# Attention over sequences, with its projections among its blocks, and routing of the experts in two rounds

## What was changed

In the cross-attention VectorE takes, after the residual of each sequence, the statistics of the next phase's input norm, and GpSimd the inverse root one chunk later; the query mask, the copy of the turned outputs, the values' bias on VectorE and the keys' copy on ScalarE change places. In the attention over sequences only the first half of queries and keys and one block of values are projected ahead of the blocks; the rest is projected among the first blocks. GpSimd adds the output bias to `env.y` in the meantime. The output projection, the residual and the first norm move into the experts' phase, the norm as two fused operations (subtract and gain, then scale and shift). Each sequence's rows are turned as soon as they are normed, and routing runs in two rounds, sequences 0 to 5 and 6 to 7; running counts are summed by TensorE instead of VectorE. Scatters begin with the first round's tokens, and the rows are read back as experts 0 to 1 and 2 to 7. At the end, gathers wait only for the residual that used their slot's semaphore, the inverse roots are taken in groups of 4, 3 and 1, and the scaled rows overwrite the gathered ones.

```diff
+            def next_rstd(b):
+                pool.wait_ge(env.s_next_var, b + 1)
+                pool.tensor_tensor(env.next_mv[:, b, 3:4], env.next_mv[:, b, 2:3], env.minus_half[0:T, 0:1], ALU.pow)\
+                    .then_inc(env.s_next_rstd, 1)
...
+                    if c == 1 and b >= 1:
+                        next_rstd(b - 1)
+            next_rstd(B - 1)
...
+                    if c == 2 and n < B:
+                        keep_kT(n)
                     exponential(b, c, 0)
                     exponential(b, c, 1)
-                    if n < B:
-                        if c == 0:
-                            keep_xT(n)
-                            keep_cT01(n)
-                        if c == 2:
-                            keep_kT(n)
+                    if c == 0 and n < B:
+                        keep_xT(n)
+                        keep_cT01(n)
...
+                dve.wait_ge(s_res, b + 1)
+                dve.bn_stats(env.next_stats[:, b, :], env.x[:, b, :]).then_inc(env.s_next_stats, 1)
+                dve.wait_ge(env.s_next_stats, 2 * b + 1)
+                dve.bn_aggr(env.next_mv[:, b, 0:2], env.next_stats[:, b, :]).then_inc(env.s_next_stats, 1)
+                dve.wait_ge(env.s_next_stats, 2 * b + 2)
+                dve.tensor_scalar(env.next_mv[:, b, 2:3], env.next_mv[:, b, 1:2], EPS, None, ALU.add)\
+                    .then_inc(env.s_next_var, 1)
...
-                    if n < B and c == 2:
-                        mask_queries(n)
+                    if c == 1 and b >= 1:
+                        keep_oT(b - 1)
                     if step(b, c) >= 1:
                         sums(*divmod(step(b, c) - 1, NT))
+                    if c == 1 and n < B:
+                        mask_queries(n)
                     if c == 1 and n + 1 < B:
                         normalise(n + 1)
-                    if c == 1 and b >= 1:
-                        keep_oT(b - 1)
+                    if c == 2 and n < B:
+                        add_bias(n)
                     if c == 2 and b >= 1:
                         add(b - 1)
-                    if c == 2 and n < B:
-                        add_bias(n)
...
         names = [("xT", b) for b in range(B)]
-        names += [("qkT", m, n) for n in range(2) for m in range(4)]
-        names += [("v", u) for u in range(BL)]
+
+        names += [("qkT", m, 0) for m in range(4)] + [("v", 0)]
         for u in range(BL + 4):
-            names += [("S", u, 0), ("S", u, 1)] * (u < BL) + [("PT", u - 2)] * (0 <= u - 2 < BL)
+            names += [("qkT", 3, 1)] * (u == 3) + [("v", u + 1)] * (3 <= u < BL - 1)
+            names += [("S", u, 0), ("S", u, 1)] * (u < BL) + [("v", u + 1), ("qkT", u, 1)] * (u < 3)
+            names += [("PT", u - 2)] * (0 <= u - 2 < BL)
             names += [("O", u - 3)] * (0 <= u - 3 < BL) + [("oT", u - 4)] * (u >= 4)
-        names += [("out", b) for b in range(B)]
...
-            pool.wait_ge(s_var0, 1)
-            pool.tensor_tensor(mv0[:, :, 3], mv0[:, :, 2], env.minus_half[0:T, 0:B], ALU.pow).then_inc(s_rstd0, 1)
-            rstd_by_sequence(pool, env, mv, s_var, s_rstd)
+            pool.wait_ge(ahead.loaded, ahead.all)
+            for b in range(B):
+                ring.wait_read(pool, ("xT", b), 0)
+                pool.tensor_tensor(env.y[:, b, :], env.y[:, b, :], bo[:], ALU.add)
...
-            norm_columns(dve, mv0, stats0, lambda k: env.x[:, k, :], B, T, s_stats0, s_var0, 1.0, EPS)
-            dve.wait_ge(s_rstd0, 1)
             for b in range(B):
-                dve.tensor_scalar(env.y[:, b, :], env.x[:, b, :], mv0[:, b, 0:1], mv0[:, b, 3:4],
+                dve.wait_ge(env.s_next_rstd, b + 1)
+                dve.tensor_scalar(env.y[:, b, :], env.x[:, b, :], env.next_mv[:, b, 0:1], env.next_mv[:, b, 3:4],
                                   ALU.subtract, ALU.mult).then_inc(s_in, 1)
...
+            for m in range(4):
+                queries_or_keys(m, 0)
+            values(0)
+            for m in range(4):
+                ring.wait_read(pe, ("qkT", m, 0), 0)
             for u in range(BL + 4):
+                if u == 3:
+                    queries_or_keys(3, 1)
+                if 3 <= u < BL - 1:
+                    values(u + 1)
+                if u == 3:
+                    for m in range(4):
+                        ring.wait_read(pe, ("qkT", m, 1), 0)
                 if u < BL:
...
+                if u < 3:
+                    values(u + 1)
+                    queries_or_keys(u, 1)
...
-            def add_bias(b):
-                src = ring.wait_full(dve, ("out", b), 0)
...
-                              s_z, s_g, s_y)
...
+        ROUNDS = [range(0, 6), range(6, B)]
+        ROWS = [range(0, 2), range(2, E)]
+
+        names = [("out", b) for b in range(B)]
+        names += [("yT", 0), ("yT", 1), ("logits", 0)] + [("yT", b) for b in range(2, 6)]
+
+        names += [("yT", 6), ("loc", 0), ("loc", 1), ("logits", 1), ("yT", 7)]
+        names += [("dT", e) for e in range(2)]
...
+            def inverse_roots(lo, hi):
+                pool.wait_ge(s_var, hi)
+                pool.tensor_tensor(mv[:, lo:hi, 3], mv[:, lo:hi, 2], env.minus_half[0:T, 0:hi - lo], ALU.pow)\
+                    .then_inc(s_rstd, hi - lo)
+
+            def scatter(b):
+                pool.wait_ge(s_row, 1 if b in ROUNDS[0] else 2)
+                pool.wait_ge(s_y, b + 1)
                 pool.indirect_dma_start(env.slots, bass.IndirectOffsetOnAxis(ap=row[0:T, b:b + 1], axis=0),
                                         env.y[:, b, :], None).then_inc(s_rows_out, 16)
+
+            def gather(b):
+                pool.indirect_dma_start(rows[:, b, :], None, env.slots,
+                                        bass.IndirectOffsetOnAxis(ap=row[0:T, b:b + 1], axis=0))\
+                    .then_inc(s_gathered[b % 3], 16)
+
+            for b in range(B - 1):
+                inverse_roots(b, b + 1)
+            scatter(0)
+            scatter(1)
+            inverse_roots(B - 1, B)
+            for b in range(2, B):
+                scatter(b)
             for b in range(B):
                 pool.tensor_tensor(env.x[:, b, :], env.x[:, b, :], be2[:], ALU.add)
             pool.wait_ge(stored, 16 * E)
             for e in range(E):
                 ring.wait_read(pool, ("dT", e), 0)
-
-            def gather(b):
-                pool.indirect_dma_start(rows[:, b, :], None, env.slots,
-                                        bass.IndirectOffsetOnAxis(ap=row[0:T, b:b + 1], axis=0))\
-                    .then_inc(s_gathered[b % 3], 16)
-
-            for b in range(3):
+            for b in range(B):
+                if b >= 3:
+                    pool.wait_ge(s_res, B + b - 2)
                 gather(b)
-            for b in range(B):
-                if b + 3 < B:
-                    pool.wait_ge(s_res, B + b + 1)
-                    gather(b + 3)
-                pool.wait_ge(s_var, B + b + 1)
-                pool.tensor_tensor(mv[:, b, 3:4], mv[:, b, 2:3], env.minus_half[0:T, 0:1], ALU.pow)\
-                    .then_inc(s_rstd, 1)
+                if b == 6:
+                    inverse_roots(B, B + 4)
+            inverse_roots(B + 4, B + 7)
+            inverse_roots(B + 7, B + 8)
...
             act.wait_ge(s_rows_out, 16 * B)
-            for i in range(2):
-                act.dma_start(rows[:, 4 * i:4 * i + 4, :],
-                              env.slots[4 * i * CAP:4 * (i + 1) * CAP, :].rearrange("(e p) d -> p e d", p=CAP))\
-                    .then_inc(s_rows_in, 16)
+            for i, group in enumerate(ROWS):
+                lo, hi = group[0], group[-1] + 1
+                act.dma_start(rows[:, lo:hi, :], env.slots[lo * CAP:hi * CAP, :].rearrange("(e p) d -> p e d", p=CAP))\
+                    .then_inc(s_rows_in[i], 16)
...
+            def statistics(n, y, gamma, to):
+
+                dve.wait_ge(s_res, n + 1)
+                dve.bn_stats(stats[:, n, :], y).then_inc(s_stats, 1)
+                dve.wait_ge(s_stats, 2 * n + 1)
+                dve.bn_aggr(mv[:, n, 0:2], stats[:, n, :]).then_inc(s_stats, 1)
+                dve.wait_ge(s_stats, 2 * n + 2)
+                dve.tensor_scalar(mv[:, n, 2:3], mv[:, n, 1:2], EPS, None, ALU.add).then_inc(s_var, 1)
+                dve.scalar_tensor_tensor(to, y, mv[:, n, 0:1], gamma, ALU.subtract, ALU.mult).then_inc(s_z, 1)
+
+            def scaled(n, out, src, shift):
+                dve.wait_ge(s_rstd, n + 1)
+                dve.wait_ge(s_z, n + 1)
+                return dve.scalar_tensor_tensor(out, src, mv[:, n, 3:4], shift, ALU.mult, ALU.add)
+
+            def add_attention(b):
+                src = ring.wait_full(dve, ("out", b), 0)
+                dve.tensor_tensor(env.y[:, b, :], env.y[:, b, :], src[0:T, 0:D], ALU.add)\
+                    .then_inc(ring.free(("out", b)), 1)
+                ring.wait_read(dve, ("out", b), 0)
+                dve.sem_inc(s_res, 1)
+
+            def finish_first(b):
```

(163 more changed lines are left out.)

168 lines of the change are left out of this document (38 added, 130 removed).

## The program it belongs to

```python
# x: [8, 112, 256]
x = x + _L1_xattn_ref(_layernorm(x), ctx_1024, ctx_1024, ...)
x = x + _L1_ffn_ref(_layernorm(x), ...)

def _mha(x, w, b, ow, ob):              # L = 8 sequences, N = 112 positions: attention runs over the 8
    q, k, v = jnp.split(x @ w.T + b, 3, axis=-1)
    q, k, v = (rh(q), rh(k), rh(v))     # 4 heads of 64, [N, H, L, HD]
    attn = jax.nn.softmax(jnp.einsum('nhld,nhmd->nhlm', q, k) / np.sqrt(HD), axis=-1)
    o = jnp.einsum('nhlm,nhmd->nhld', attn, v).transpose(2, 0, 1, 3).reshape(L, N, D)
    return o @ ow.T + ob

def _moe(x, wg, w1, b1, w2, b2):        # 8 experts, hidden 1024, capacity 112 tokens each
    gates = jax.nn.softmax(xf @ wg, axis=-1)
    idx = jnp.argmax(gates, axis=-1)
    loc = jnp.sum((jnp.cumsum(mask1, 0) - 1.0) * mask1, -1)     # place in the expert, over all 896 tokens
    keep = loc < cap
    disp = jnp.zeros((E * cap, D)).at[slot].set(xf, mode='drop')
    h = jnp.einsum('ecd,edf->ecf', disp.reshape(E, cap, D), w1) + b1[:, None, :]
    y = jnp.einsum('ecf,efd->ecd', h, w2) + b2[:, None, :]
    return jnp.where(keep[:, None], gate_val[:, None] * y[slot], 0.0)

y1 = _ln(x + _mha(x, ...), ln1_g, ln1_b)
y2 = _ln(y1 + _moe(y1, ...), ln2_g, ln2_b)
```

## Where the time went without the edit

| what | value |
|---|---|
| median of 3 runs | 1398.18 us |
| profiled execution | 1394.17 us, span 1392.3 us, mean granted TensorE clock 0.895 |
| TensorE busy | 1153.5 us (83%) |
| VectorE busy | 843.7 us (61%) |
| ScalarE busy | 608.7 us (44%) |
| GpSimd busy | 254.2 us (18%) |

### One profiled run, no edit

The page is one execution under the profiler, slowest core; times in us unless marked ns, Lnnn a source line. Parts: engine busy times, 40 slices in busy tenths (PEclk is TensorE's granted clock), DMA queues, the critical chain, the costliest instruction groups (busy, mean ns, idle before and its releaser), DMA issues. The chain is left out here.

```text
span 1392.3 us, 27669 instructions
## 1 busy us (share of the span) xinstructions
PE 1153.5 (83%) x10966; PEld 815.5 (59%) x10966; DVE 843.7 (61%) x2165; ACT 608.7 (44%) x1837; POOL 254.2 (18%) x287
## 2 busy tenths in 40 slices
PE   6999968799999999999996898849877776784492
PEld 3666544466666666566675887837655454463492
DVE  3665646576766767676775683357776676266125
ACT  2444424354545554554543542235675676230000
POOL 2222203222222212122201000020211111101303
PEclk9999979899999999999997898755999998776696
DMA  5500000000000000000003210012110000750222
GB/s 200 173 0 1 1 1 0 1 1 1 1 1 1 1 1 1 1 1 1 1 2 137 87 64 2 4 49 79 54 49 1 1 2 1 258 201 0 55 76 63
DMA packets 32508, 54.86 MB, mean 39 GB/s; under 512 B 3232, under 2 KB 27293, under 8 KB 31373
## 3 DMA queue, kind: packets, MB, share of 16 engines
q1 hardware_dynamic: 30684, 50.34, 10.7%
q0 software_dynamic: 768, 1.84, 0.4%
q10 hardware_dynamic: 928, 0.92, 0.3%
HBM read 48.50 MB, written 4.59 MB: 38 GB/s over the span
## 5 line engine op out<-in xcount | busy, mean ns | idle before, releaser
L676 POOL TENSOR_TENSOR cross_rms<-cross_rms,minus_half 125x16 f32<-125x16 f32 (+1 forms) x40 | 116.1, 2901 | 379.9 <-DVE cross_rms L849 379.9
L888 PE MATMUL psum<-cross_w_kv,cross_xT 128*125 128x512 f32 x384 | 172.9, 594 | 0.0
L710 ACT ACTIVATE cross_P<-cross_P,cross_row_min 112x487 f32<-112x487 f32 x128 | 88.6, 693 | 108.1 <-DVE cross_row_min L804 107.9
L888 PEld LDWEIGHTS psum<-cross_w_kv,cross_xT 128*125 128x125 f32 x384 | 68.4, 188 | 70.5 <-issue 70.5
L820 DVE TENSOR_TENSOR cross_kn<-cross_kn,cross_rms 125x512 f32<-125x512 f32 (+1 forms) x80 | 51.7, 688 | 79.4 <-POOL cross_rms L676 79.4
L446 PE MATMUL psum<-rope_w_qkv,rope_xT 128*112 128x512 f32 x192 | 89.9, 606 | 0.9 <-ACT rope_xT L334 0.9
L1838 ACT ACTIVATE over_P<-psum,over_minus_max 125x112 f32<-125x112 f32 x256 | 86.8, 376 | 0.0
L908 PEld LDWEIGHTS psum<-cross_kT,cross_qT 64*112 64x112 f32 x1024 | 59.5, 175 | 41.6 <-issue 39.4
L842 DVE COPY cross_kn<-psum 125x512 f32<-125x512 f32 (+1 forms) x80 | 54.3, 688 | 43.0 <-ACT cross_squares L734 43.0
L804 DVE CUSTOM_DVE_ANT_0 cross_P<-psum,cross_mask_bias 112x487 f32<-112x487 f32 x128 | 79.4, 656 | 0.3 <-issue 0.3
L1888 DVE TENSOR_REDUCE over_max<-psum 125x4 f32<-125x448 f32 x96 | 55.1, 616 | 36.7 <-PE psum L2021 36.7
(11 more groups left out here) (326 smaller groups left out, 2422.9 us busy)
## 6 DMA issues: line engine op xcount, KB each, us to landing
moe_w<-in_w SPq DMA_DIRECT2D x10, 1024.0 KB, 12.7
moe_more_w<-in_w SPq DMA_DIRECT2D x6, 1024.0 KB, 13.4
rope_w_qkv<-in_L_attn_w_qkv SPq DMA_DIRECT2D x3, 1024.0 KB, 7.4
cross_ctx<-in_ctx SPq DMA_DIRECT2D x1, 3000.0 KB
over_ctx<-in_ctx SPq DMA_DIRECT2D x1, 3000.0 KB
cross_w_kv<-in_L_xattn_Wkv SPq DMA_DIRECT2D x1, 2048.0 KB
kron_b_up_then_router<-in_B_up SPq DMA_DIRECT2D x1, 2048.0 KB, 9.4
kron_a_up_then_a_down<-in_A_up SPq DMA_DIRECT2D x1, 2048.0 KB, 14.5
```

Of the source, the lines that this page charges most:

```text
L676: pool.tensor_tensor(ssq[0:n, m, 1, :], ssq[0:n, m, 0, :], env.minus_half[0:n, 0:H], ALU.pow).then_inc(s_rms, 1)
L710: act.activation(P[u % 4][:], P[u % 4][:], ACT.Exp, bias=low[:, u:u + 1], scale=-1.0, accum_out=sums[:, u:u + 1]).then_inc(s_exp, 1)
L888: last = pe.matmul(out[0:n, :], turned(m, seq)[:, k, 0:n], w[:, k, j * 512:(j + 1) * 512], start=k == 0, stop=k == KC - 1)
```

## Expected

Each stage had its own limit: no full engine in cross-attention, TensorE in the blocks, a serial chain largely on VectorE in routing. Gains of 12, 4, 4, 12, 1.5 and 0.5 us, 34 us off 1398.18, gave 1365 us, range 1351 to 1380.

## On the chip

New time over old: 0.9596, so faster.

The changed kernel takes 1346.42 us (median of 4 runs, 1340.38 to 1350.37) against 1402.61 us for the kernel before in the same comparison: a ratio of 0.9596, interval 0.952 to 0.9672. It gained some 56 us, where I had forecast 34 and a range that ended at 1351. The profiled execution took 1349.53 us with a span of 1347.7 us and a mean granted TensorE clock of 0.901.

The account below looks back on a forecast made before the run.

Parts of the forecast that it names:

- The cross-attention's order: Cross-attention, where no engine is full: reordered copies, mask and bias net 1.7 us for each of seven sequences, 12 us.
- a bank freed sooner: Cross-attention: turned outputs copied earlier free the keys' bank about 0.9 us sooner.
- a query mask that falls into a wait: Cross-attention: the query mask, 0.8 us of VectorE, falls into its wait for the third chunk's scores.
- new statistics: Cross-attention: the next norm's statistics add a cost of about 0.8 us per sequence.
- the values' bias: Cross-attention: taken ahead of the residual so that the next scores start sooner; no size of its own.
- The statistics moved ahead: Between cross-attention and next stage: the 5.2 us delay of the first scaling shrinks to some 1.5 us, gain 4 us.
- The projections among the blocks: Attention over sequences: TensorE is the limit, largely at the lower clock; mixing gains 4 us of 6 us idle time.
- strongest way to a slower kernel: Interleaved projections at half clock cost 12 us, statistics 6 us in full: 1405 us; slower by over 1%: 0.04.
- Routing: Output projection to scatters' landing: 48 us becomes about 36 us as early routing and scatters overlap, gain 12 us.
- The read back: Experts' input: the first two experts' rows no longer wait for all 5.01 us of the read, gain 1.5 us.
- last norm: End of the kernel: the last norm keeps VectorE's work and gains 0.5 us.

## Looking back

### Why the prediction was right in direction and too small in size

The kernel became faster, as forecast, by 56 us in the median instead of 34 us, and the measured 1346 us lies below the range of 1351 to 1380 us.

**The cross-attention's order was the mis-sized term, and it is the main cause of the measured gain.** The prediction gave the moves inside the cross-attention a net of 1.7 us for each of seven sequences, 12 us. Of its terms only three had a size: 0.9 us for a bank freed sooner, 0.8 us for a query mask that falls into a wait, less 0.8 us of new statistics. These come to 0.9 us, so that the other 0.8 us stood for the values' bias, taken earlier, to which no size was given. No run took that move alone. The mask with the turned outputs left 157.1 us and all four moves 150.6 us, and 5.7 of these 6.5 us are the keys' copy, so the bias is worth about 1 us for the whole stage, an estimate from these three stages. The stage from the first scores to the last residual fell from 175.6 to 153.3 us, 22.3 us. With the new order alone in the kernel before, it took 150.6 us and the kernel ran at 0.978 of the time before; with the order undone in the changed kernel it took 180.7 us. So the order is worth 27 us in the changed kernel, of 51.5 us that the stages from the first scores on gained.

What the price left out is a loop between two engines. Per sequence TensorE waited twice on VectorE: 2.76 us for the query mask, ahead of the value projection, and 0.9 to 2.4 us for the copy of the turned outputs, ahead of the keys' projection. Behind both stand scores for which VectorE waits in turn. Over the stage TensorE's two waits fell from 27.7 to 4.4 us, VectorE's wait for scores from 36.7 to 18.9 us, and the value products from 461 to 380 ns each. What TensorE now waits for most ahead of scores is ScalarE's exponentials, 16.1 us against 10.0 before. The prediction also took the period from one pair of rows, 21.4 us. Other sequences of the same trace took 23.1 us: there the value projection ran partly at half clock, 4.54 us instead of 2.85, so that the kernel before had more to lose per sequence than was counted.

**The moves can't be added up one by one, as I did.** The mask's move alone gained nothing: the kernel took 1.0026 of the time before (0.9985 to 1.0067), with a stage of 182.3 us in its profile. With the turned outputs copied ahead of the sums as well, the kernel took 0.985 and the stage 157.1 us. The mask's move alone pushes the wait to the other projection: TensorE stood 3.11 us for the outputs' bank, the keys' projection took 4.45 us in that sequence where it takes 2.76 us at full clock, and VectorE stood 5.58 us. Only the two together shorten both waits.

**The keys' copy on ScalarE was missing from the sum.** Put back alone it made the stage 5.7 us longer (159.0 us). In the kernel before ScalarE stood 4.24 us ahead of the third chunk's exponentials, room enough for a copy of 1.05 us. With the copy behind the first exponentials and the mask moved, TensorE stood 8.4 us for it over the stage.

**The statistics moved ahead came out as forecast.** The gap between the last residual and the first scaling fell from 5.5 to 1.9 us, against 4 us in the sum. Their cost in the stage ahead was 2.7 us (153.3 less 150.6) where the prediction counted 0.8 us per sequence. VectorE was busy 5.1 us longer there (119.7 to 124.8 us), so about half of it fell into its waits.

**The projections among the blocks were undersized.** I took 4 us, holding that TensorE bounds the blocks and that mixing moves work. The stretch from the first scaling to the output projection fell by 8.2 us, and with the projections put back ahead of the blocks it was 9.3 us longer, 56.5 us. The step that failed is that I took TensorE's half clock in the blocks as given. With the projections ahead, TensorE stood 2.17 us after the first block's scores, its clock fell to half there, and four transposes took 1.11 us where they take 0.66 us at full clock. The blocks took 29.8 us at a mean granted clock of 0.71. With projections among the blocks its longest wait there was 1.05 us, the granted clock was 1.00, and the blocks took 31.9 us. So 40 projection products were taken in for 2.1 us. The prediction's strongest way to a slower kernel, half clock in the mixed projections, didn't occur. The Trainium skill, page "TensorE: Matmul & The Clock Gate", section "HAM oscillation — how this bites in real kernels", describes a loop whose waits, there on DMA, put the clock back again and again, so that each next group of products starts at the low rate. The traces here agree only in part. A wait of 2.17 us on ScalarE came before the fall, but the clock then stayed at half from 1198 to 1215 us, through some 10 us of products with hardly a wait between them. And projections among the blocks don't make full clock certain: with the query mask put back in the changed kernel the blocks held the same projections and had a granted clock of 0.87.

**Routing: the total was close, partly by luck.** Forecast 12 us, measured 14.0 us from the output projection to the landed scatters. The forecast took 48 us for the stretch before, but that ends where the last scatter is issued; with its landing of 2.54 us the same rows give 50.7 us. For the stretch after it took 36 us, while the steps that had a size (16.8 us of norm, 5 and 4 us of routing, 2.5 us of scatters) add up to 28 us; the measured 36.7 us is near the total and doesn't confirm the steps. The prediction expected the two rounds to hide scatters behind the last sequences. With a single round the stretch took 39.9 us instead of 36.7, so the rounds give 3.2 us. The other 10.8 us come with the rest of that stretch's rewrite, which wasn't taken apart, so that how they divide isn't shown: a norm of two fused operations at 2.17 us per sequence instead of 2.69 us, rows turned and gated while others are normed, and running counts on TensorE. The first round holds VectorE for 6 us in front of the last two sequences, and that eats most of what it hides.

**The read back** gave 2.7 us against 1.5, the **last norm** 0.8 us against 0.5.

**What stays open.** The value projection waited 2.76 us for the mask both in the kernel before and with the mask put back in the changed one. In the kernel before it then took 2.85 us at full clock in one sequence and 4.54 us at 0.62 in the next, and so on in turn; in the other it took 5.48 us at half clock in five successive sequences. The length of that wait alone doesn't explain it, and what in the work around it does wasn't tried. So how much of the 27 us is shorter waiting and how much is clock stays open.

### What to carry to other kernels

When two engines feed each other within a period, list every wait of the one on the other and what stands behind it, and price a reordering by all the waits that it leaves, not by the duration of the instruction that moves: here a pair of moves paid 18 us in its stage, and one of the two alone paid nothing. Where TensorE runs at half clock among short products with gaps, independent products put into the gaps can cost almost nothing; here 40 of them cost 2 us. Splitting a serial step into rounds pays only for what the first round doesn't delay; here that left 3 us of 14.

### What the runs showed that I had not expected

Putting back the query mask alone cost more than half of what putting back all four moves cost: the kernels took 0.9746 and 0.9849 of the time before, against 0.9596 with none put back. In the two profiles the stage was even longer with the mask alone (184.9 against 180.7 us), but the first is of the slowest and the second of the fastest of four executions, so that order isn't shown. In the first, the values' bias, moved ahead of the residual, makes VectorE stand 2.96 us for a value projection that is late and at half clock.

With the mask late, 12 value products took 5.48 us at a granted clock of 0.50, and 2.75 us in the changed kernel at 1.00; over the stage the mean granted clock was 0.79 against 0.90. In that profile the mean of a value product over the stage was 600 ns, against 461 ns in the kernel before, which has a wait of the same length in front of it. TensorE's two waits on VectorE came to 19.1 us there and to 27.7 us in the kernel before, and yet the stage was 9 us longer, with TensorE busy 139.9 against 123.8 us: the waits alone don't tell a stage's length, the clock has to be read with them.
